# A recurrent scan and a routed mixture of experts: three places for row numbers, two for finished rows, group 2's rows ahead of the passes

### What does this kernel compute?

```python
def _L0_attn_ref(x, A, B, C, D, gamma, beta):          # x: 2 x 2048 x 256, 128 states
    xB = jnp.einsum('bsd,nd->bsn', x, B)
    def step(state, xb_t):
        state = jnp.tanh(state @ A.T + xb_t)
        return (state, state)
    _, states = jax.lax.scan(step, init, jnp.swapaxes(xB, 0, 1))
    out = jnp.einsum('bsn,dn->bsd', states, C) + D * x
    y = out + x
    return (y - mu) * jax.lax.rsqrt(var + LN_EPS) * gamma + beta
def _L0_ffn_ref(...):                                  # 8 experts in 2 groups of 4, 128 wide
    scores = jax.nn.sigmoid(x @ router_weight.T)
    # one group of experts for each row, in it the top two; comb: their normalised scores
    g = jnp.einsum('th,ehi->tei', x, w_gate)
    u = jnp.einsum('th,ehi->tei', x, w_up)
    y = jnp.einsum('tei,eih->teh', _silu(g) * u, w_down)
    routed = jnp.einsum('teh,te->th', y, comb).reshape(b, s, h)
    shared = _silu(hidden_states @ sw_gate) * (hidden_states @ sw_up) @ sw_down
    return routed + shared
x = _layernorm(x + _L0_attn_ref(x, ...))
x = _layernorm(x + _L0_ffn_ref(x, ...))
```

### What was edited?

Row numbers (`row_id`) get three places in place of two, and the semaphore that counts landed scatters becomes three, one for each place. Finished rows `z2` get a second buffer, and the small tiles of their statistics are doubled; `close` moves from unit 2 to unit 3, its deviations from unit 3 to 4, and `finish` and `send` from unit 4 of pass i + 1 to units 0 and 1 of pass i + 2, two tiles each. The buffer `y1` is dropped: y and all that follows from it is written over x(D + 1) in `xskip`. Group 2's rows are projected in the second sweep at step 19 and normalised before group 0's routing; passes begin with the rows of group 3. Group 0's permuted tiles go to PSUM banks 0 to 3 and its weights to bank 4, its permutation stands ahead of group 1's logits. The `again` copy is adapted to it.

```diff
-        y1 = sb("y1", [P, 2, T4, DM])
+        z2_odd = sb("z2_odd", [P, T4, DM])
...
-        row_id = sb("row_id", [P, 2, T4], I32)
+        row_id = sb("row_id", [P, 3, T4], I32)
...
+        def y1(g, par, sems):
+            return xskip[:, g * T4:(g + 1) * T4, :] if sems is main else again_rows[par]
+        def ps_rows(g, t):
+            return ps_misc[t % 2] if g else bank[t]
+        def ps_weights(g):
+            return ps_misc[0] if g else ps_y[0]
+        def sent_by(i):
+            return sum(TILES[k] for k in range(i % 3, i + 1, 3)) if i >= 0 else 0
...
TensorE:
+                if i == 19:
+                    pe.wait_ge(main.y1_done, 4)
+                    project(2, 2 * T4, main)
                 if i == 27:
-                    pe.wait_ge(main.y1_done, 4)
+                    pe.wait_ge(main.y1_done, 6)
                     turn_x2(0, 0, main)
...
             places(0)
-            logits(1, main)
             for t in range(T4):
                 permute_main(0, t)
+            logits(1, main)
             turn_comb(0)
...
ScalarE:
-            def sums(before, tiles, downs, sems):
+            def sums(par, tiles, ring, sent, downs, sems):
                 act.wait_ge(sems.down_done, downs)
-                if not isinstance(before, int) or before:
-                    act.wait_ge(sems.out_sent, before * 16)
+                if not isinstance(sent, int) or sent:
+                    act.wait_ge(sems.out_sent[ring], sent * 16)
...
             at = offsets(0)
-            scores(1, main)
             for t in range(T4):
                 put(0, t, at)
+            scores(1, main)
             put_comb(0, at)
...
+                if j == 0 and i >= 2:
+                    finish(i - 2, i % 2, TILES[i - 2], main)
                 if j == 1 and i:
-                    sums(TB[i - 1], TILES[i - 1], unit(i, 0), main)
+                    sums((i - 1) % 2, TILES[i - 1], (i - 3) % 3, sent_by(i - 3), unit(i, 0), main)
...
-                if j == 4 and i:
-                    finish(i - 1, TILES[i - 1], main)
+                if (i, j) == (NP, EP):
+                    finish(NP - 1, (NP - 1) % 2, TILES[NP - 1], main)
...
VectorE:
+            rows(2, 2, main)
+            scale_rows(2, 2, main)
+            sum_rows(2, 2, main)
+            sum_moments(2, 2, main)
             choose_group(0, main)
...
                 if j == 0:
-                    note_rows(i, i % 2, TILES[i], TB[i - 1] if i else 0, main)
+                    note_rows(i, i % 3, TILES[i], i % 3, sent_by(i - 3), main)
...
-                g = due(n, 2 * EP, 2)
+                g = due(n, 2 * EP, 3)
                 if g is not None:
-                    rows(g, g % 2, main)
+                    rows(g, g % 3, main)
...
-                if j == 2 and i:
-                    close(TB[i - 1], TILES[i - 1], main)
...
+                if j == 3 and i:
+                    close((i - 1) % 2, TB[i - 1], TILES[i - 1], main)
...
GpSimd:
+            deviations1(2, 2, main)
+            deviations2(2, 2, main)
...
-                if j == 3 and i:
-                    deviations3(i - 1, TB[i - 1], TILES[i - 1], main)
...
+                if j == 4 and i:
+                    deviations3(i - 1, (i - 1) % 2, TB[i - 1], TILES[i - 1], main)
                 if 1 <= i <= G - 5 and j == 4:
                     rows_in(i + 4)
-                if j == 4 and i:
-                    send(i - 1, (i - 1) % 2, TB[i - 1], TILES[i - 1], main)
+                if j in (0, 1) and i >= 2:
+                    half = TILES[i - 2] // 2
+                    send(i - 2, i % 2, (i - 2) % 3, TB[i - 2], TILES[i - 2], main, range(j * half, (j + 1) * half))
+                if (i, j) == (NP, EP):
+                    send(NP - 1, (NP - 1) % 2, (NP - 1) % 3, TB[NP - 1], TILES[NP - 1], main)
```

More of the change, by code:

```diff
@@ L112, in ssm_moe_kernel @@
         x2T = wu_flat[:, 2 * GT:4 * GT].rearrange("p (k t) -> p k t", k=KT)
-        z2 = wd_flat[:, 0:T4 * DM].rearrange("p (t d) -> p t d", t=T4)
+        z2_even = wd_flat[:, 0:T4 * DM].rearrange("p (t d) -> p t d", t=T4)
         x2_parts = wd_flat[:, T4 * DM:2 * T4 * DM].bitcast(F16).rearrange("p (a t d) -> p a t d", a=2, t=T4)
-        y1 = sb("y1", [P, 2, T4, DM])
+        z2_odd = sb("z2_odd", [P, T4, DM])
         st = sb("st", [P, 3, T4, 6])
[L118 to L122, removed]
+        mv1, mv2 = sb("mv1", [P, 3, T4, 2]), sb("mv2", [P, 3, T4, 2])
+        mv3 = sb("mv3", [P, 2, T4, 2])
+        rstd1, rstd = sb("rstd1", [P, 3, 2, T4]), sb("rstd", [P, 3, 2, T4])
+        rstd3 = sb("rstd3", [P, 2, 2, T4])
+        shift2, shift3 = sb("shift2", [P, 3, T4]), sb("shift3", [P, 2, T4])
         neghalf = sb("neghalf", [P, T4])
@@ L176, in ssm_moe_kernel, with __init__ @@
             sem("zeros_known"), sem("offsets_known"), sem("pass_step"), sem("pass_known"))
-        x_again, turned_again, xT_again, res_again, states_here = (
-            sem("x_again"), sem("turned_again"), sem("xT_again"), sem("res_again"), sem("states_here"))
+        x_again, turned_again, xT_again, skip_again, res_again, states_here = (
+            sem("x_again"), sem("turned_again"), sem("xT_again"), sem("skip_again"), sem("res_again"), sem("states_here"))
+        z2s = [z2_even, z2_odd[:, :, :]]
+        again_rows = [xT[:, :, :, :].rearrange("p k l c -> p (k l c)")[:, i:i + T4 * DM].rearrange("p (t d) -> p t d", t=T4)
+                      for i in (GT, N // 2 + GT)]
         class Sems:
-            def __init__(self, prefix):
+            def __init__(self, prefix, sends):
                 self.c_done, self.y1_done = sem(prefix + "c_done"), sem(prefix + "y1_done")
@@ L205, in __init__ @@
                     sem(prefix + "rstd3_ready"))
-                self.out_ready, self.out_sent = sem(prefix + "out_ready"), sem(prefix + "out_sent")
-        main, again = Sems(""), Sems("again_")
+                self.out_ready, self.out_sent = sem(prefix + "out_ready"), [sem(f"{prefix}out_sent{i}") for i in range(sends)]
+        pos_mm, pos_step, perm_ready, outside_step = sem("pos_mm"), sem("pos_step"), sem("perm_ready"), sem("outside_step")
+        main, again = Sems("", 3), Sems("again_", 1)
+        def y1(g, par, sems):
+            return xskip[:, g * T4:(g + 1) * T4, :] if sems is main else again_rows[par]
         x_dram = x.rearrange("b s d -> (b s) d").rearrange("(p l) d -> p l d", l=L)
         out_rows = out.rearrange("b s d -> (b s) d")
+        def ps_rows(g, t):
+            return ps_misc[t % 2] if g else bank[t]
+        def ps_weights(g):
+            return ps_misc[0] if g else ps_y[0]
         pairs = list(range(L // 2))
@@ L352, in project @@
                 for half in range(2):
-                    if half and sems is main and g >= 2:
+                    if half and sems is main and g >= 3:
                         pe.wait_ge(main.th_done, g)
@@ L395, in permute_main @@
                 if t == 0:
-                    pe.wait_ge(main.perm_ready, g + 1)
+                    pe.wait_ge(perm_ready, g + 1)
                     pe.wait_ge(main.x2_low, g + 1)
-                    if g == 0:
-                        pe.wait_ge(main.th_done, 2)
-                    else:
+                    if g:
                         pe.wait_ge(main.y1_done, 2 * min(g + 2, G))
-                if t >= 2:
+                if t >= 2 and g:
                     pe.wait_ge(main.placed, g * 2 * T4 + 2 * (t - 1))
-                permute(t, perm[:, t, :], main)
+                permute(t, perm[:, t, :], ps_rows(g, t), main)
             def turn_comb(g):
@@ L569, in front_late @@
                     pe.wait_ge(main.placed, g * 2 * T4)
-                    turn_x2(g, g % 2, main)
-                g = due(n, 2 * EP + 1, 2)
+                    turn_x2(g, g % 3, main)
+                g = due(n, 2 * EP + 1, 3)
                 if g is not None:
@@ L956, in rows @@
                             dve.wait_ge(skip_done, (g + 1) * T4)
-                        if not isinstance(g, int):
+                        if sems is again:
                             dve.wait_ge(sems.x2_turned, g * KT)
                             dve.wait_ge(sems.x2_low, g)
[L960 to L963, removed]
+                    nc.vector.tensor_tensor(y1(g, par, sems)[:, 2 * half:2 * half + 2, :],
                                             ps_misc[1 - half][:, :].rearrange("p (j d) -> p j d", j=2),
@@ L1077, in then @@
                     done += 1
-                    ins.then_inc(main.pos_step, 1)
-                    dve.wait_ge(main.pos_step, g * POS_STEPS + done)
-                dve.wait_ge(main.pos_mm, g + 1)
+                    ins.then_inc(pos_step, 1)
+                    dve.wait_ge(pos_step, g * POS_STEPS + done)
+                dve.wait_ge(pos_mm, g + 1)
                 here = g * T4
@@ L1110, in inner, with note_rows, close @@
                     nc.vector.tensor_tensor(h[:, m % 2, 0:w], ps_comb[:, 0:w], gu[:, m % 2, 0:w], ALU.mult).then_inc(sems.h_done, 1)
```

(58 more changed lines are left out.)

86 lines of the change are left out of this document (44 added, 42 removed).

### What did one profiled run look like?

One profiled execution on the slowest core, in us unless ns is written; L12 is line 12 of the kernel. 1 busy time (PEld: TensorE's weight loads), 2 busy tenths in 40 slices (PEclk: granted clock), 3 DMA queues, 4 the chain that ended last, 5 costly groups with the idle time before them and its releaser, 6 DMA issues.

```text
span 397.4 us, 7368 instructions
## 1 busy us (share of the span) xinstructions
PE 314.7 (79%) x2255; PEld 233.5 (59%) x2255; DVE 229.1 (58%) x671; ACT 186.1 (47%) x442; POOL 204.2 (51%) x326
## 2 busy tenths in 40 slices
PE   5999998866676498789939795969779879795960
PEld 5899887744465375457617363636446546584850
DVE  2346986328949819927990897099536615161430
ACT  1555225561753752853636264517644643453421
POOL 7895023314442782776395535635381555745632
PEclk9999999759999889969979998969898999998995
DMA  7990000000000000000001000100010010101000
GB/s 192 331 329 5 0 2 0 2 0 2 2 2 0 2 27 2 0 2 27 3 0 41 13 2 0 55 1 2 0 54 1 2 55 0 54 2 53 28 3 31
DMA packets 6811, 13.20 MB, mean 33 GB/s; under 512 B 1000, under 2 KB 3568, under 8 KB 6768
## 3 DMA queue, kind: packets, MB, share of 16 engines
q1 hardware_dynamic: 5232, 8.47, 6.8%
q0 software_dynamic: 1536, 4.20, 3.0%
HBM read 8.47 MB, written 4.19 MB: 32 GB/s over the span
## 4 chain that ended last, share of the span: by engine, by line
DVE 23%; PE 17%; issue 7%; POOL 7%; DMA 5%; ACT 3%; POOLq 0%; DVEq 0%; ACTq 0%
PE bank L454 7%; PE bank L431 7%; POOL out_dram L1358 5%; DMA out_dram<-wd,row_id 5%; DVE st L942 4%; DVE wg L1106 2%; DVE wu L1110 2%; ACT wd L750 1%; DVE ahead L1038 1%; DVE y L963 1%; DVE y L983 1%; DVE mv L946 1%; DVE score L1004 1%; DVE y L973 1%; DVE wu L1103 1%
## 5 line engine op out<-in xcount | busy, mean ns | idle before, releaser
L1314 POOL TENSOR_TENSOR h<-wu,h 128x512 f16<-128x512 f32 (+1 forms) x54 | 51.3, 951 | 74.6 <-ACT h L736 74.2
L431 PE MATMUL bank<-xT,wg 128*128 x324 | 67.3, 346 | 8.1 <-ACT comb_sorted L720 3.8
L454 PE MATMUL bank<-wd,h 128*128 (+1 forms) x504 | 72.7, 296 | 1.1 <-POOL h L1314 1.1
L727 ACT ACTIVATE wg<-bank,g_un 128x512 f32<-128x512 f32 (+1 forms) x54 | 32.0, 592 | 82.0 <-PE bank L431 52.9
L431 PE MATMUL bank<-xT,wu 128*128 x324 | 64.5, 336 | 0.0
L454 PEld LDWEIGHTS bank<-wd,h 128*128 128x128 f16 x504 | 51.6, 107 | 11.1 <-POOL h L1314 2.0
L1117 DVE CAST row_id<-bank 128x4 int32<-128x4 f32 (+1 forms) x10 | 1.6, 161 | 87.2 <-DMA out_dram<-wd,row_id 75.1
L431 PEld LDWEIGHTS bank<-xT,wg 128*128 (+1 forms) x324 | 31.8, 102 | 29.9 <-issue 13.1
L1358 POOL DMA_INDIRECT out_dram<-wd,row_id x32 | 32.6, 1019 | 32.1 <-ACT wd L750 25.2
L431 PEld LDWEIGHTS bank<-xT,wu 128*128 (+1 forms) x324 | 32.3, 100 | 23.9 <-issue 1.1
L1106 DVE SCALAR_TENSOR_TENSOR wg<-bank,u_un,wg 128x512 f32<-128x512 f32 (+1 forms) x44 | 27.3, 620 | 24.0 <-PE bank L431 14.9
(11 more groups left out here) (182 smaller groups left out, 568.3 us busy)
## 6 DMA issues: line engine op xcount, KB each, us to landing
xres<-in_L_attn_x_dram SPq DMA_DIRECT2D x7, 512.0 KB, 6.0
wd<-in_L_ffn_w_down_dram SPq DMA_DIRECT2D x1, 1024.0 KB, 6.8
xres<-in_L_attn_x_dram SPq DMA_DIRECT2D x2, 256.0 KB, 2.9
out_dram<-wd,row_id POOLq DMA_INDIRECT x32, 2.4
states<-in_L_attn_B_dram SPq DMA_DIRECT2D x1, 128.0 KB, 2.0
D_bc<-in_L_attn_D_dram SPq DMA_DIRECT2D x1, 128.0 KB, 5.1
beta_bc<-in_L_attn_beta_dram SPq DMA_DIRECT2D x1, 128.0 KB, 7.4
states<-in_L_attn_C_dram SPq DMA_DIRECT2D x1, 128.0 KB
```

Of the source, the lines that this page charges most:

```text
L431: last = pe.matmul(ps[:, 0:w], up_rows[which][pw][:, part], x2_sorted[:, k * 2 + px, bass.ds(col, w)], start=first, stop=(k == KT - 1 and ...
L454: last = pe.matmul(ps_y[t // 2][:, (t % 2) * DM:(t % 2 + 1) * DM], h16[:, m % 3, ph, t * P:(t + 1) * P], down_rows[pw][:, rows], start=(fi ...
L727: nc.scalar.activation(sg[:, m % 2, 0:w], ps_g[:, 0:w], ACT.Silu, scale=g_un[:, 0:1]).then_inc(sems.silu_done, 1)
L1314: nc.gpsimd.tensor_tensor(h16[:, m % 3, 1, 0:w], h[:, m % 2, 0:w], h16[:, m % 3, 0, 0:w], ALU.subtract).then_inc(sems.h_low, 1)
```

### What were the times without the change?

| | before |
|---|---|
| median of 3 runs | 401.82 us (398.14 to 402.32) |
| the profiled execution | 399.13 us, its span 397.4 us |
| granted TensorE clock, mean | 0.915 |
| TensorE (PE) busy | 314.7 us, 79% |
| VectorE (DVE) busy | 229.1 us, 58% |
| GpSimd (POOL) busy | 204.2 us, 51% |
| ScalarE (ACT) busy | 186.1 us, 47% |
| DMA, mean | 33 GB/s |

### What was expected?

A closed loop through scatters and VectorE's row numbers was taken to bound the middle passes, with TensorE below it. Long passes 16 us, short passes 3, early rows and banks about 2 less 1: 401.8 - 20 = 382 us, range 368 to 396.

### Faster or slower?

Faster: a run takes 11.2% less time than it did.

| | before | changed |
|---|---|---|
| median, beside each other | 400.02 us (4 runs, 398.14 to 402.32) | 354.64 us (4 runs, 353.70 to 358.14) |
| ratio to before | | 0.888, 95% interval 0.879 to 0.897 |
| the profiled execution | 399.13 us, span 397.4 us | 353.79 us, span 352.0 us |
| granted TensorE clock, mean | 0.915 | 0.942 |

Medians are over all runs, ratios over those within 1.5% of the fastest run of their kernel.

What follows compares the result with a forecast made beforehand.

Steps and rivals of the forecast that it cites:

- A closed loop through the scatter: Mid-kernel passes: VectorE's next row numbers wait for landed scatters, 37.5 us apart, 75.1 us idle; the added places open it.
- I take 33.5, which is 4 us from each of about four long passes: Long passes mid-kernel: from 37.5 us apart to 33.5 us each, 16 us in all.
- TensorE's 30.1 us of busy time in a pass: Long passes: limit below the loop, scaled to 37.5 us from 32.06 us busy in a 40 us stretch.
- the order inside a pass: Passes: split sends and later statistics stand ahead of GpSimd's low parts and VectorE's routing; a risk, no term in the sum.
- The short passes: Short passes, which also wait for scatters: 3 us gained together.
- Group 2's rows and group 0's banks: Pass 0 and VectorE's 8.5 us wait before first routing: perhaps 2 us gained, TensorE's extra projection takes back about 1.
- The way to the other side: Passes stay as long, group 2's rows delay the first routing: about 406 us; chance 0.06 for slower.

### Why was the prediction right in direction and wrong in size?

The prediction was 382 us in a range of 368 to 396; the kernel took 354.64 us (ratio to before 0.888, interval 0.879 to 0.897). All that follows stands on the traces of both kernels and on six altered kernels, each timed beside the kernel before.

- **A closed loop through the scatter: right, but it is the smaller part.** The prediction said that the long passes were set by VectorE's wait for the scatters (75.1 us in all) before it may write the next row numbers, and that more places would lift it. With only the third place put into the kernel before it took 387.22 us against 399.89: 12.7 us. With this wait alone put back into a kernel that had all of the change but the later order, the ratio to before rose from 0.970 to 1.002. Lifting it gives so little because VectorE's routing still came late: TensorE waited for the weights (15.2 us) and the inner products (12.7 us) as before, and more for GpSimd (7.0 us, 1.1 before), and VectorE still stood idle 48.8 us for the matmul that computes the row numbers.
- **The failed step: "I take 33.5, which is 4 us from each of about four long passes".** The term of the long passes, 16 of the 20 us, was sized too small. Five passes of four tiles gained 6.0, 9.0, 7.5, 8.8 and 5.1 us, 36.4 us, and ended at 26.4 to 30.0 us. Two errors made it. First, I put the floor at TensorE's 30.1 us of busy time in a pass, read from a stretch with a granted clock of 0.87, and stayed above even that. At 1.00 about 200 matmuls are busy 27.7 us. Slow matmuls behind a wait are part of the wait's price, and go with it: 13.1 of the 31.3 us that passes 2 to 5 lost.
- **Second, the order inside a pass, which I had only as a risk.** The prediction gave it no term in the sum and wrote that the later statistics of finished rows would stand ahead of VectorE's routing. They do the opposite: they move from ahead of `choose_two` to behind `weigh`. With the statistics alone put back into the changed kernel it took 372.04 us, 17.4 us more, and TensorE waited 14.6 us for the weights, against 4.8. The prediction read the later, split sends as a risk for GpSimd's low parts of the hidden rows (what rounding to fp16 leaves of them), and they relieve them: with finish and the four sends alone put back in a row into unit 4 it took 379.10 us, 24.5 us more. A good half of that lies in the last three passes and the close, where low parts waited behind 4.9 us of sends and TensorE for them (9.6 us, 2.1 in the changed kernel). The rest lies in passes 2 to 6: GpSimd's work, held up by the sends, then ran without a pause beside VectorE's routing, and in four of the five one tiny VectorE operation took 2.71 to 5.16 us in place of 0.17.
- **The short passes: undersized.** 3 us were forecast for those that wait for scatters. Passes 1, 7 and 8 gained 3.3, 1.5 and 3.8 us, 8.6 together.
- **Group 2's rows and group 0's banks, forecast at about 2 us less 1: nothing that shows.** Group 2's rows fill VectorE's 8.5 us wait as foreseen and pass 0 fell from 24.8 to 21.2 us. With them put back into pass 0 the whole kernel took 354.43 us, no different: the first row numbers came 2.3 us sooner and pass 1 was 1.9 us shorter, which makes up for a pass 0 of 24.7 us. The banks were not tried by themselves.
- **The way to the other side, no shorter passes and a later first routing, 406 us: it did not come about.** The first row numbers come 1.3 us later, but every pass before the last is shorter.

The main cause, stated outright: of the 45 us about 12.7 come from the third place for row numbers, and 32.6 from moving the statistics of finished rows behind the routing, with their deviations a unit later, and finish and send to the pass after, two by two (387.24 us with these at their old places and all else as changed, 354.64 us with them moved). The two moves share part of this: alone they cost 17.4 and 24.5 us, together 32.6. The second buffer of finished rows, y over x(D + 1), group 2's early rows and group 0's banks bring nothing of their own under the old order, within the 2 us or so of the intervals, for that same kernel with all of them (387.24 us) and the kernel before with the third place alone (387.22 us) take the same time. By the program's order the second buffer is what lets the sends stand so late, since the next pass's sums are copied out meanwhile. Under the new order only group 2's rows were taken back. What was not tried either is whether late sends in one burst, without the split, would do as well, and what the later statistics alone would bring in the kernel before.

The last pass and the close took 35.0 us, against 33.2 before. Six sends now stand in it where two stood. That they cost the 1.8 us was not tested.

### What carries over to other kernels?

Once the widest wait is lifted, the next ones take over: look at what else stands in program order ahead of the result that TensorE needs, and move all that nobody needs soon (statistics of finished rows, sends) behind it. An engine that only issues transfers holds up what stands behind it in its queue, and the backlog may then run beside another engine's short operations and stretch them, so look in each pass at what follows a burst of sends and compare the durations of the same small operation. And when the floor of a stage is read from TensorE's busy time, read it at full granted clock.

### What did the runs show of the hardware?

- **The clock follows the waits.** In the kernel with statistics, finish and sends at their old units TensorE was idle for 4.35 us ahead of the weights' matmul, and the twelve down matmuls behind it took 2.74 us at a granted clock of 0.51; the same twelve take 1.47 us at 1.00. This is the step from 2.4 to 1.2 GHz. In passes 2 to 5 of the changed kernel, in which TensorE is idle for 1 to 2 us each, the granted clock is 1.00 throughout; the same passes of the kernel before had 0.86 to 0.95. The Trainium skill, page "TensorE: Matmul & The Clock Gate", section "Part 1: The HAM clock gate", says that the clock is gated by how busy the array has lately been and has two states. The trace agrees.
- **Tiny VectorE operations wait out GpSimd's operations.** In that same kernel an addition over 128 x 4 elements, 0.17 us elsewhere, took 1.10 us from 201.20 us while GpSimd's low part ran from 201.12 for 1.15 us. The write of the weights, 0.19 us elsewhere, took 2.21 us from 202.99 us while GpSimd's x(D + 1) ran from 202.81 for 2.34 us. It is not one operation only: with finish and sends put back, a maximum over 128 x 8 elements, 0.17 us elsewhere, began at 265.95 us and ended at 271.11, when GpSimd had done four operations back to back (266.58 to 271.07). The Trainium skill, page "GPSIMD Engine Reference", section "Specifications", says that GpSimd shares its SBUF interfaces with VectorE, in contention with VectorE's instructions that have two SBUF inputs or a two-port mode. The trace agrees for the write of the weights and for the maximum, which have two inputs in SBUF; the addition has one, and its mode is not in the trace. In the changed kernel the weights are written at 192.42 us in 0.21 us, before GpSimd begins x(D + 1) at 196.14 us. So a late result is also the one that falls beside the long operation; how much of the 17.4 us this makes was not measured by itself.
- **Issuing an indirect DMA occupies GpSimd.** One send of a tile of 128 rows of 256 numbers held GpSimd for 0.97 to 1.27 us (once 2.87 us) in the traces of the kernel before, the changed one and the one with the sends put back. In a burst of four the sends start 1.28 to 1.43 us apart, and a send lands 2.4 to 2.5 us after its issue (medians).
